# Expert rows fetched into two buffers in turn, and copied by VectorE into the buffer that is turned

## What was changed

Two buffers side by side, `rows_ring`, take the fetched rows of even and odd passes. The first three fetches (two in flight) go out ahead of the loop, each later one when VectorE has copied the rows that lay in its half. VectorE copies the rows of pass p + 1 from the ring into `rows_in` at the head of pass p, ahead of the bias add of the first product; it waits for the fetch and for the turning of the rows of pass p. TensorE waits for that copy where it waited for the fetch. The loop of GpSimd is written for pairs of passes, and one more fetch is made at the end. The tables of row numbers have two more columns.

```diff
-COLS = PASSES + 2
+COLS = PASSES + 4
...
     rows_in = moe.place("rows_in", [128, D])
+    rows_ring = moe.place("rows_ring", [128, 2 * D])
...
-    pass_from = moe.place("pass_from", [128, 1], I32)
+    pass_from = [moe.place(f"pass_from{i}", [128, 1], I32) for i in range(2)]
...
         def gather(p):
-            if p:
-                pool.wait_ge(turned_in, p)
-            pool.indirect_dma_start(rows_in[:], None, h_rows,
-                                    bass.IndirectOffsetOnAxis(ap=from_row[:, p:p + 1], axis=0)).then_inc(fetched, 16)
+            if p >= 2:
+                pool.wait_ge(rows_brought, p - 1)
+            pool.indirect_dma_start(rows_ring[:, D * (p % 2):D * (p % 2 + 1)], None, h_rows,
+                                    bass.IndirectOffsetOnAxis(ap=from_row[:, p:p + 1], axis=0)).then_inc(fetched[p % 2], 16)
...
-        def gather_ahead(p):
-            pool.wait_ge(turned_in, p + 2)
-            pool.tensor_copy(pass_from[:], from_row[:, bass.ds(p + 2, 1)]).then_inc(from_copied, 1)
+        def gather_ahead(p, parity):
+            pool.wait_ge(rows_brought, p + 2)
+            pool.tensor_copy(pass_from[parity][:], from_row[:, bass.ds(p + 3, 1)]).then_inc(from_copied, 1)
             pool.wait_ge(tables_done, TABLE_TO)
-            pool.wait_ge(from_copied, p + 2)
-            pool.indirect_dma_start(rows_in[:], None, h_rows, bass.IndirectOffsetOnAxis(ap=pass_from[:], axis=0)).then_inc(fetched, 16)
+            pool.wait_ge(from_copied, p + 1)
+            pool.indirect_dma_start(rows_ring[:, D * parity:D * (parity + 1)], None, h_rows,
+                                    bass.IndirectOffsetOnAxis(ap=pass_from[parity][:], axis=0)).then_inc(fetched[parity], 16)
...
         gather(0)
         gather(1)
+        gather(2)
         pool.wait_ge(tables_done, TABLE_TO)
-        for p in range(BLOCKS - 1):
-            gather(p + 2)
+        for p in range(BLOCKS - 2):
+            gather(p + 3)
             scatter(p)
...
         def passes_between(first, end):
-            with pool.Fori(first, end) as p:
-                with pool.If(p + 1 < passes):
-                    gather_ahead(p)
-                    scatter_of(p)
+            with pool.Fori(first // 2, end // 2) as pair:
+                for n in range(2):
+                    with pool.If(2 * pair + (n + 1) < passes):
+                        gather_ahead(2 * pair + n, (n + 1) % 2)
+                        scatter_of(2 * pair + n)
...
+        def bring(p, first=False):
+            if first:
+                dve.wait_ge(fetched[0], 16)
+                dve.tensor_copy(rows_in[:], rows_ring[:, 0:D]).then_inc(rows_brought, 1)
+            else:
+                dve.wait_ge(fetched[0], 16 * (p >> 1) + 16)
+                dve.wait_ge(fetched[1], 16 * ((p + 1) >> 1))
+                dve.wait_ge(turned_in, p)
+                dve.tensor_copy(rows_in[:], rows_ring[:, bass.ds((p & 1) * D, D)]).then_inc(rows_brought, 1)
...
+        bring(0, True)
         begin = 0
         for b in range(BLOCKS):
             which = b % 2

             def one_pass(p):
+                bring(p + 1)
                 up_biased(which, p)
                 down_biased(which, p)

+            bring(begin + 1)
             up_biased(which, begin)
...
         def turn_rows(p, first=False):
-            pe.wait_ge(fetched, 16 * p + 16)
+            pe.wait_ge(rows_brought, p + 1)
```

More of the change, by code:

```diff
@@ L447, in gps_layer @@
     w1_loaded, w2_loaded = ([sem(f"{name}{i}") for i in range(2)] for name in ("w1_loaded", "w2_loaded"))
-    fetched, turned_in, rowsT_done, up_mm, up_done, up_turned, up_act, down_mm, down_done, stored, from_copied, to_copied = sems(
-        "fetched turned_in rowsT_done up_mm up_done up_turned up_act down_mm down_done stored from_copied to_copied")
+    fetched = [sem(f"fetched{i}") for i in range(2)]
+    rows_brought, turned_in, rowsT_done, up_mm, up_done, up_turned, up_act, down_mm, down_done, stored, from_copied, to_copied = sems(
+        "rows_brought turned_in rowsT_done up_mm up_done up_turned up_act down_mm down_done stored from_copied to_copied")
     experts_over = sem("experts_over")
@@ L593, in _ @@
     def _(pool):
-        pool.sem_inc(from_copied, BLOCKS)
-        pool.sem_inc(to_copied, BLOCKS - 1)
+        pool.sem_inc(from_copied, BLOCKS - 2)
+        pool.sem_inc(to_copied, BLOCKS - 2)
         pool.memset(dst_sb[:, FULL:EC], 0).then_inc(pads_made, 1)
@@ L700, in passes_between @@
         def passes_between(first, end):
-            with pool.Fori(first, end) as p:
-                with pool.If(p + 1 < passes):
-                    gather_ahead(p)
-                    scatter_of(p)
-        passes_between(BLOCKS - 1, 24)
+            with pool.Fori(first // 2, end // 2) as pair:
[3 more added lines that the diff above has]
+                        scatter_of(2 * pair + n)
+        passes_between(BLOCKS - 2, 24)
         with pool.If(passes > 25):
@@ L709, in _ @@
         with pool.If(passes > 37):
-            passes_between(36, PASSES - 1)
+            passes_between(36, PASSES)
         scatter_last(passes)
         pool.wait_ge(stored, 16 * passes)
+        pool.wait_ge(fetched[0], 16 * ((passes + 3) >> 1))
+        pool.wait_ge(fetched[1], 16 * ((passes + 2) >> 1))
         pool.wait_ge(turned_in, passes + 1)
```

## The computation

```python
T, D, E, K, DFF = 1250, 512, 64, 2, 256
h = _ln(x, ln1_g, ln1_b)                                  # [T, D]
logits = (h @ Wr) @ codebook.T / TEMP
vals, idx = top_k(softmax(logits), K)
combine = zeros((T, E)).at[arange(T)[:, None], idx].set(vals / sum(vals))
eh = silu(einsum('td,edf->tef', h, W1) + b1)              # 512 -> 256
eo = einsum('tef,efd->ted', eh, W2) + b2                  # 256 -> 512
moe = einsum('te,ted->td', combine, eo)
shared = (silu(h @ Ws1 + bs1) @ Ws2 + bs2) * 0.25
hmoe = moe + shared
...                                                       # layer norm, a last dense block, residuals
```

## Baseline

| | before |
|---|---|
| time, median of 3 runs | 781.42 us (777.93 to 782.62) |
| the profiled execution's own time | 778.58 us |
| its span | 776.4 us |
| PE, DVE, ACT, POOL busy | 82%, 56%, 31%, 38% of the span |
| DMA traffic | 120.74 MB, mean 156 GB/s |
| chain of waits, by engine | PE 21%, DMA 16%, DVE 10%, SP's queue 6%, issue 5% |
| of the chain: fetch into `rows_in`, addressed by `pass_from` / `from_row` | 5.2% / 4.8% |
| of the chain: scatter of `down`, addressed by `pass_to` | 1.8% |

### Its profile

One profiled execution on the slowest core, in us unless ns is written; L12 is line 12 of the kernel. 1 busy time (PEld: TensorE's weight loads), 2 busy tenths in 40 slices (PEclk: granted clock), 3 DMA queues, 4 the chain that ended last, 5 costly groups with the idle time before them and its releaser, 6 DMA issues.

```text
span 776.4 us, 12378 instructions
## 1 busy us (share of the span) xinstructions
PE 635.7 (82%) x3878; PEld 457.7 (59%) x3878; DVE 435.3 (56%) x780; ACT 243.4 (31%) x522; POOL 294.9 (38%) x310
## 2 busy tenths in 40 slices
PE   1679999998759999848869999988887778882866
PEld 1567888887657885436745766666443333331655
DVE  6777997989967885767833233333221112226751
ACT  2524334243624431445401323223111111211742
POOL 2178888878787830000011121111222224441431
PEclk9779999999699997555969999999899899997799
DMA  9111111112121101031598999999999783226412
GB/s 281 52 24 23 19 22 23 21 21 77 23 66 23 23 11 40 1 119 40 175 343 276 353 366 361 361 366 368 346 366 356 271 270 116 96 95 171 132 56 66
DMA packets 48015, 120.74 MB, mean 156 GB/s; under 512 B 11204, under 2 KB 14523, under 8 KB 47960
## 3 DMA queue, kind: packets, MB, share of 16 engines
q1 hardware_dynamic: 33924, 90.80, 34.9%
q0 software_dynamic: 10224, 22.20, 9.8%
q10 hardware_dynamic: 3812, 7.02, 3.0%
HBM read 106.15 MB, written 13.83 MB: 155 GB/s over the span
## 4 chain that ended last, share of the span: by engine, by line
PE 21%; DMA 16%; DVE 10%; SPq 6%; issue 5%; ACT 3%; POOL 1%; POOLq 0%; DVEq 0%; ACTq 0%
PE bank L1630 11%; DMA rows_in<-h_rows,pass_from 5%; DMA rows_in<-h_rows,from_row 5%; PE bank L1937 3%; PE bank L1914 3%; PE bank L1901 2%; DMA expert_out<-down,pass_to 2%; DMA biases<-in_expert_biases 2%; SPq L555 1%; SPq L553 1%; SPq L547 1%; SPq L573 1%; DVE eo L1569 1%; SPq L545 1%; DMA expert_out<-down,to_row 1%
## 5 line engine op out<-in xcount | busy, mean ns | idle before, releaser
L642 POOL DMA_INDIRECT rows<-t_rows,dst_sb x157 | 197.2, 1256 | 75.2 <-issue 46.0
L1157 DVE TENSOR_SCALAR onehot<-node_of_col,src_f 128x1260 fp32r<-128x1260 f16 x157 | 133.4, 879 | 6.6 <-PE bank L1684 6.2
L1684 PE MATMUL bank<-onehot,rows_hl 128*128 128x378 f32 (+1 forms) x471 | 122.4, 373 | 17.0 <-DVE onehot L1157 13.6
L1684 PEld LDWEIGHTS bank<-onehot,rows_hl 128*128 128x128 f32 x471 | 88.5, 196 | 38.0 <-issue 19.8
L654 POOL DMA_INDIRECT rows_in<-h_rows,from_row x17 | 16.8, 986 | 182.0 <-DVE to_row L1511 94.3
L1525 DVE TENSOR_TENSOR down<-bank,biases 128x512 f32<-128x512 f32 x32 | 22.1, 691 | 101.2 <-PE bank L1937 68.3
L786 ACT ACTIVATE rows<-rows,weight_sb 128x64 f32<-128x64 f32 x157 | 41.8, 337 | 117.4 <-DMA rows<-t_rows,dst_sb 117.4
L1914 PE MATMUL bank<-lane,rowsT 128*32 128x256 f32 x1024 | 65.8, 400 | 7.9 <-issue 4.8
L1937 PE MATMUL bank<-lane,upT 128*32 128x512 f32 x512 | 66.1, 636 | 3.0 <-issue 2.4
L988 ACT ACTIVATE upT<-bank 128x256 f32<-128x256 f32 x32 | 12.3, 383 | 166.9 <-PE bank L1924 164.1
L1914 PEld LDWEIGHTS bank<-lane,rowsT 128*32 128x32 f32 x1024 | 35.6, 115 | 44.0 <-issue 30.1
(11 more groups left out here) (310 smaller groups left out, 1213.6 us busy)
## 6 DMA issues: line engine op xcount, KB each, us to landing
lane<-in_experts SPq DMA_DIRECT2D x128, 512.0 KB, 8.9
biases<-in_expert_biases SPq DMA_DIRECT2D x64, 64.0 KB, 10.7
wqkv_raw<-in_wqkv_t SPq DMA_DIRECT2D x1, 3072.0 KB, 12.0
rows<-t_rows,dst_sb POOLq DMA_INDIRECT x157, 2.7
x_sb<-in_x SPq DMA_DIRECT2D x5, 448.0 KB
h_rows<-h_tile SPq DMA_DIRECT2D x10, 224.0 KB
eo<-expert_out SPq DMA_DIRECT2D x5, 448.0 KB
eo<-expert_out ACTq DMA_DIRECT2D x5, 448.0 KB
```

Source lines behind the costliest of these rows:

```text
L642: pool.indirect_dma_start(rows[slot][:, c, :], None, t_rows, bass.IndirectOffsetOnAxis(ap=dst_sb[:, chunk:chunk + 1], axis=0)).then_inc(ga ...
L1157: dve.tensor_scalar(onehot[chunk % OH_RING][:], node_of_col[:].rearrange("p t c -> p (t c)"), src_f[:, chunk:chunk + 1], None, ALU.is_equa ...
L1684: last = pe.matmul(agg[b], rows_hl[chunk // BC % HL_RING][:, chunk % BC, :], onehot[chunk % OH_RING][:, lo * PW:hi * PW], start=(chunk == ...
```

## Timing with the edit

New time over old: 0.9884, so faster.

The changed kernel took 771.62 us (median of 4 runs, 769.70 to 771.99) against 780.25 us before (4 runs on the same chip): 0.9884 of the time before, 95% interval 0.9847 to 0.9921, which is 8.6 us. Run again later it took 0.9909 (0.9881 to 0.9938).

What follows compares the result with a forecast made beforehand. Bounds: DMA engines full at 359 GB/s from 515 to 601 us, and round trips of fetch and scatter. Gains of 3 us at the start, 1 earlier, 4.5 from 601 to 640 us, about 8 together: 773.5 us, range 763 to 784.

Steps and rivals of the forecast that it cites:

- The start: Start of the expert stage: the second fetch no longer ends after the first up bias; some 3 us of waiting go.
- A loaded pass: Loaded expert passes: scatter, bias add and issue remain, 6.57 + 0.69 + about 1 us, some 8.3 us against 8.8 before.
- The step that missed: Expert stage ahead of 601 us: with the DMA engines full, the change gains perhaps 1 us.
- the next step: From 601 to 640 us: ceiling 9.3 us if bytes moved at 359 GB/s; half taken, 4.5 us, as the scatter stays.
- The last passes: Last, unloaded passes: the copy, at most 0.69 us, fits VectorE's idle 0.94 us; gain and cost even.
- The way to the slow side: Copy outgrows VectorE's 0.94 us gap, delays up bias 0.5 us in some 25 passes: 790 us; slower by over 1%: 0.11.

Runs made afterwards that it cites:

- this part alone: The kernel before, with only the second fetch put into a buffer and semaphore of its own beside the first, no copy on VectorE: 779.94 us, 0.9966 of before.

## Afterwards

### Why the prediction was right, and where one step was not

The forecast was 773.5 us, 8 us below the 781.42 us then known for the kernel before; 771.62 us and 8.6 us were measured (780.25 us before), inside the range of 763 to 784. The expert stage goes through 32 passes of 128 rows, each with one fetch of rows and one scatter of results; passes are counted from 0.

The main cause of the outcome: the change hides the round trip of the row fetch, and that pays only where the DMA engines are not full with weights, behind pass 16. Passes 16 to 22 took 53.3 us before and 48.0 and 46.1 us in two traces of the changed kernel, 5.3 and 7.2 us of the 8.0 and 8.7 us by which the expert stage got shorter. In the chain of waits from 541 to 640 us the fetch had 46% before and is not among its steps after, while the scatter went from 21% to 58%. Two things keep the gain at 1%. From pass 1 to 16 the engines are full (DMA share 1.03 in passes 10 to 16): these last six passes took 47.8 us before, 49.7 and 50.8 us after, and of the 3.4 us by which the second pass begins sooner, 1.4 and 0.2 us are left at pass 16. Behind it the scatter of the result is a round trip of like length that runs beside the fetch and sets the passes instead: when the result buffer was doubled as well, passes 16 to 22 took 42.9 us (one trace); when it alone was doubled, the kernel stayed at 1.0015 of its time (0.9981 to 1.0050).

Not settled is a part of the 2.6 us gained in passes 20 to 22. There the granted clock of TensorE was 0.89 before and 1.00 and 0.99 after, and it differs from trace to trace: with the second fetch held back at the start, in a kernel that else is the changed one, it was 0.76, and the two passes took 15.7 us, more than before the change.

Step by step:

- The start: some 3 us of waiting were forecast to go, since the second fetch no longer waits for the first. The second pass begins 3.4 us sooner (25.4 for 28.8 us behind the row tables), and 3.8 us sooner with this part alone. The size came out partly by luck: the waiting of TensorE was 1.82 us, and another 1.4 us came from its clock, which the forecast did not count. How much of that lead reaches the end was not settled: with this part alone the kernel took 0.9966 of its time, interval 0.9925 to 1.0007.
- A loaded pass: at least 8.3 us were forecast, from one scatter, one bias add and the issue, against 8.8 us before. Passes 10 to 20 took 8.6 us each before and 8.5 and 8.4 us after, and the first scatters of the changed kernel there start 8.6 us apart (542.78, 551.39 and 559.95 us). The size was right, and it kept the forecast from counting the fetches in full. It is no floor: later two scatters took 5.11 and 5.37 us, and the turns with them 7.0 and 7.3 us (612.84, 619.86 and 627.13 us).
- The step that missed: that the full DMA engines ahead of 601 us would "allow perhaps 1 us". Passes 10 to 16 took 47.8 us before and 49.7 and 50.8 us after: 2 to 3 us of the lead were given back there. It hid behind the next step: from 601 to 640 us 4.5 us were to be gained, half of a ceiling, and half was a guess. Passes 16 to 22, which lie about there, gained 5.3 and 7.2 us. So the sum came out in part because these two errors cancel. Over the same passes the engines moved 283 and 295 GB/s after and 261 before, which says no more than that the same work was done in less time; between 601 and 640 us they moved 279 and 308 GB/s after and 273 before.
- The last passes: even was forecast, and passes 22 to 31 went from 49.5 to 48.7 us. The copy took 0.43 us, under the bound of 0.69; behind it the up bias still waits 0.20 us for TensorE in the pass at 685 us, while in some passes it follows the copy at once.
- The way to the slow side, a copy that holds up the bias add, is real, but by its wait and not by its arithmetic: with one fetch in flight in place of two the copy waits for its rows in seven of the last passes, 11.0 us in all, and the kernel took 787.27 us, 0.75% more than before the change.

The Trainium skill, "DMA: Bandwidth & Descriptors", section "Queues, rings and completion order", says that each DMA engine serves the queues that have work in turn, packet by packet. The traces agree with that in direction: in the kernel before a fetch took 7.36 us from issue to landing at 566 us, where the weights stream, and 3.34 us at 669 us, behind the last of them. The same page of the Trainium skill, in its table "Specifications", puts the share of one core in the memory's bandwidth at about 358 GB/s; the full stretch here (515 to 601 us) moved 359 GB/s before and 362 after, and single slices of the page of the profile show up to 368, a little above that figure.

### What to carry to other kernels

When a chain of waits shows one transfer in nearly every turn of a loop, look for the transfer that runs beside it: freeing the first buys only what the second leaves, and the price of both is read by doubling both buffers. First split the loop where the DMA engines stop being full: ahead of that point a hidden round trip brought almost nothing here. A copy that stands between a transfer and its user belongs on an engine that has a gap there, and its transfer must land before the copy's turn comes, or all that stands behind the copy on that engine waits with it. Count the turns of a loop from a fixed point of the stage, not from the start of the span, before one trace is set against another.

### What the runs showed of the hardware that was not expected

A short wait of TensorE can cost nearly twice its length. Before the change TensorE stood idle for 1.82 us until the second fetch had landed at 409.80 us, and the twelve products behind it took 4.16 us; in the changed kernel, with no such wait, the same twelve took 2.79 us. Chain of waits, kernel before and changed kernel:

```profile
409.84 0.86 PE bank L1901 x4
410.70 4.16 PE bank L1630 x12
```

```profile
408.92 2.79 PE bank L1652 x12
```

The windows over them, before and changed (the third number from the end is the granted clock):

```profile
409.80:415.00 5.20, 5.16 (x20) 3.90 (x24) 0.79 (x2) 1.23 (x2) 0.94 (x1) 0.67 0.98 301
```

```profile
408.30:412.00 3.70, 3.70 (x22) 2.65 (x24) 1.63 (x3) 1.61 (x3) 0.00 (x0) 1.00 1.02 344
```

The granted clock was 0.67 on the mean after the wait, part of it at the lower of its two levels (1.2 and 2.4 GHz), and 1.00 without it. Of the 3.4 us gained at the start, 1.4 us are this. With one fetch in flight in place of two the wait was 2.04 us, the twelve products took 3.77 us, and the clock was 0.67 too (412.1 to 417.3 us). It is not so each time: with the result buffer alone doubled and the fetch as before, TensorE waited 1.71 us at the same place, the twelve products took 2.77 us, and the clock stayed at 1.00 (407.6 to 412.0 us).

The copy of 128x512 floats within SBUF took 0.43 us where the bias add of the same size, which reads PSUM, takes 0.69 us. The Trainium skill, "VectorE: DVE Perf Modes", section "Mode 2×_2P — use both read ports for one tensor", says that an operation with one tensor operand in SBUF can use both read ports and so runs twice as fast even in fp32; the two times agree with that in direction.
